# Row maximum over two PSUM banks in one VectorE instruction

## What was changed

VectorE reduces two neighbouring banks in one instruction, into two columns of `row_max`. TensorE makes the two units of a pair one behind the other, at the place where the even unit stood; the odd unit's place is left empty. It signals after the second, and ahead of the first it waits for the reduction of the pair that used the same banks.

```diff
--- before.py
+++ after.py
@@ -241,7 +241,8 @@
 
         def unit(t, n):
 
-            return [3 * t + n] if 3 * t + n < UNITS else []
+            m = 3 * t + n
+            return [m, m + 1] if m % 2 == 0 and m < UNITS else []
 
         def buf_of(b, t):
             return (13 * b.off + t) % 2
@@ -417,10 +418,12 @@
             if p == 0:
                 pe.wait_ge(d_kst[b.par][j], use(16 * SLOTS, b))
             banks = 4 if ahead else 2
-            if u >= banks:
-                pe.wait_ge(s_red, nth(UNITS, b, u - banks))
-            nc.tensor.matmul(ps[:, max_bank(u, ahead), 0:n], q_max[b.par][:, p, :, :], k_stack[b.par][0:QROWS, p, c0:c0 + n],
-                             start=True, stop=True).then_inc(s_mx, 1)
+            if u >= banks and u % 2 == 0:
+                pe.wait_ge(s_red, nth(UNITS // 2, b, (u - banks) // 2))
+            last = nc.tensor.matmul(ps[:, max_bank(u, ahead), 0:n], q_max[b.par][:, p, :, :], k_stack[b.par][0:QROWS, p, c0:c0 + n],
+                                    start=True, stop=True)
+            if u % 2:
+                last.then_inc(s_mx, 1)
 
         def pe_mrow(pe, b):
             pe.wait_ge(s_mpart, nth(1, b))
@@ -675,12 +678,13 @@
 
         def dve_red(v, b, u, ahead=False):
             j, p = divmod(u, PAIRS)
-            v.wait_ge(s_mx, nth(UNITS, b, u))
-            nc.vector.tensor_reduce(row_max[:, j, p:p + 1], ps[:, max_bank(u, ahead), 0:MAX_PART[j][1]], axis=AX.X,
+            bank = max_bank(u, ahead)
+            v.wait_ge(s_mx, nth(UNITS // 2, b, u // 2))
+            nc.vector.tensor_reduce(row_max[:, j, p:p + 2], ps[:, bank:bank + 2, 0:MAX_PART[j][1]], axis=AX.X,
                                     op=ALU.max).then_inc(s_red, 1)
 
         def dve_mpart(v, b):
-            v.wait_ge(s_red, nth(UNITS, b, UNITS - 1))
+            v.wait_ge(s_red, nth(UNITS // 2, b, UNITS // 2 - 1))
             nc.vector.tensor_reduce(neg_max[:, :], row_max[:, :, :].rearrange("q j p -> q p j"), axis=AX.X,
                                     op=ALU.max).then_inc(s_rowmax, 1)
             v.wait_ge(s_rowmax, nth(1, b))
@@ -732,7 +736,7 @@
             last.then_inc(s_vb, 1)
             v_link(v, nc.vector.tensor_copy(w_kr[L][:, 0, :], w_k[L][:, :]))
             nc.vector.tensor_tensor(w_kr[L][:, 1, :], w_k[L][:, :], w_kr[L][:, 0, :], ALU.subtract).then_inc(s_wr, 1)
-            for u in range(UNITS):
+            for u in range(0, UNITS, 2):
                 dve_red(v, b0, u, ahead=True)
             dve_mpart(v, b0)
             dve_mrow(v, b0)
@@ -742,7 +746,7 @@
                     for t in range(NKT):
                         for n in range(3):
                             if (b + 1).exists():
-                                for u in unit(t, n):
+                                for u in unit(t, n)[0:1]:
                                     dve_red(v, b + 1, u)
                         if t == NKT - 2 and (b + 1).exists():
                             dve_mpart(v, b + 1)
@@ -790,7 +794,7 @@
             pool_q(po, b, q_cur[b.par][0:QROWS, :, :, :]).then_inc(s_qcur, 1)
 
         def pool_qmax(po, b):
-            wait_then_count(po, s_mx, nth(UNITS, b - 2, UNITS - 1))
+            wait_then_count(po, s_mx, nth(UNITS // 2, b - 2, UNITS // 2 - 1))
             pool_q(po, b, q_max[b.par][:, :, :, :]).then_inc(s_qmax, 1)
 
         def pool_keys_ahead(po, L, chunks):
```

## The program it belongs to

```python
q, k, v = (split(q), split(k), split(v))          # 16 heads of 8
energy = jnp.einsum('bhqd,bhkd->bhqk', q, k) * scale
attn = jax.nn.softmax(energy, axis=-1)            # over 1601 keys
out = jnp.einsum('bhqk,bhkd->bhqd', attn, v)
```

## Where the time went without the edit

| stretch, us | PE busy | DVE busy | ACT busy | granted TensorE clock |
|---|---|---|---|---|
| 0 to 80 (first batch's preparation) | 42.15 | 46.85 | 23.94 | 0.72 |
| 200 to 320 (loop over batches, layer 0) | 119.66 | 91.34 | 95.24 | 1.00 |
| 860 to 980 (loop over batches, layer 1) | 119.69 | 91.47 | 95.28 | 1.00 |

### One profiled run, no edit

How to read it: one execution, slowest core, us unless ns; L and a number is a source line. 1 busy time by engine, 2 the same in 40 slices (tenths; PEclk the granted TensorE clock), 3 DMA queues, 4 the chain that set the end, 5 groups by cost and what they waited for, 6 DMA issues and landing times.

```text
span 1266.6 us, 37684 instructions
## 1 busy us (share of the span) xinstructions
PE 1120.0 (88%) x14181; PEld 796.5 (63%) x14182; DVE 868.6 (69%) x1768; ACT 824.3 (65%) x1198; POOL 627.9 (50%) x566
## 2 busy tenths in 40 slices
PE   5489999999999996879998499999999999995644
PEld 3157777777777773348996167777777777764523
DVE  5667777777777766883115767777777777746567
ACT  3167878878778764534443178788787788774644
POOL 4747765777667602421112657667776677401500
PEclk8589999999999997878998599999999999996566
DMA  7999799999999850010115999899999999800000
GB/s 135 136 121 130 116 132 124 124 126 117 130 119 127 103 118 1 1 43 18 50 26 62 139 128 118 132 128 120 128 116 127 122 123 129 94 3 1 1 1 17
DMA packets 143277, 116.72 MB, mean 92 GB/s; under 512 B 47568, under 2 KB 128600, under 8 KB 143192
## 3 DMA queue, kind: packets, MB, share of 16 engines
q1 hardware_dynamic: 143200, 115.68, 68.4%
HBM read 33.26 MB, written 0.52 MB: 27 GB/s over the span
## 4 chain that ended last, share of the span: by engine, by line
PE 79%; DVE 9%; SPq 4%; DMA 3%; issue 2%; ACT 2%; POOL 2%; POOLq 0%; ACTq 0%
PE ps L450 18%; PE ps L422 16%; PE ps L438 15%; PE ps L402 7%; PE ps L396 5%; PE ps L1170 4%; PE ps L1158 4%; DMA arena<-k_parts 3%; SPq L299 2%; PE ps L465 1%; PE ps L428 1%; PE ps L870 1%; SPq L289 1%; PE ps L385 1%; SPq L313 1%
## 5 line engine op out<-in xcount | busy, mean ns | idle before, releaser
L679 DVE TENSOR_REDUCE row_max<-ps 128x1 f32<-128x401 f32 (+1 forms) x1024 | 577.7, 573 | 169.3 <-PE ps L422 145.7
L598 ACT ACTIVATE probs<-ps 128x1024 f32<-128x1024 f32 (+1 forms) x416 | 425.7, 1023 | 99.2 <-PE ps L438 89.5
L422 PE MATMUL ps<-arena,q_max 96*128 96x401 bf16 (+1 forms) x1024 | 349.6, 349 | 30.6 <-DMA arena<-k_parts 22.1
L450 PE MATMUL ps<-probs,v_sb 128*18 128x128 f32 x6656 | 263.5, 276 | 0.7 <-ACT probs L598 0.7
L438 PE MATMUL ps<-q_cur,arena 98*128 98x128 bf16 (+1 forms) x3328 | 256.6, 220 | 0.0
L438 PEld LDWEIGHTS ps<-q_cur,arena 98*128 98x128 bf16 (+1 forms) x3328 | 218.3, 99 | 35.9 <-issue 5.2
L772 POOL TENSOR_TENSOR k_rest<-k_rest,k_parts 128x512 f32<-128x512 f32 (+1 forms) x128 | 123.3, 964 | 186.1 <-ACT k_rest L582 185.8
L450 PEld LDWEIGHTS ps<-probs,v_sb 128*18 128x18 f32 x6656 | 146.6, 97 | 82.5 <-issue 71.5
L422 PEld LDWEIGHTS ps<-arena,q_max 96*128 96x128 bf16 x1024 | 102.5, 101 | 143.0 <-issue 107.7
L612 POOL TENSOR_TENSOR ctx_r<-ctxT,ctx_r 128x512 fp32r<-128x512 f32 x84 | 107.0, 1275 | 135.9 <-ACT ctx_r L606 135.9
L580 ACT ACTIVATE k_parts<-ps,b_k 128x512 bf16<-128x512 f32 (+1 forms) x128 | 76.2, 595 | 98.5 <-PE ps L396 56.2
(11 more groups left out here) (239 smaller groups left out, 1150.6 us busy)
## 6 DMA issues: line engine op xcount, KB each, us to landing
arena<-k_parts SPq DMA_DIRECT2D x576, 128.0 KB, 5.2
ctxT<-in_ctx SPq DMA_DIRECT2D x96, 256.0 KB, 4.3
arena<-in_w SPq DMA_DIRECT2D x16, 256.0 KB, 2.8
arena<-k_parts SPq DMA_DIRECT2D x192, 16.2 KB, 4.1
q_compact<-q_parts SPq DMA_DIRECT2D x24, 128.0 KB, 9.6
ctxT<-in_ctx SPq DMA_DIRECT2D x32, 32.5 KB, 5.9
x_tok<-in_x SPq DMA_DIRECT2D x1, 512.0 KB, 4.1
out<-x_tok SPq DMA_DIRECT2D x8, 64.0 KB, 1.7
```

The source lines that it names most:

```text
L422: nc.tensor.matmul(ps[:, max_bank(u, ahead), 0:n], q_max[b.par][:, p, :, :], k_stack[b.par][0:QROWS, p, c0:c0 + n], start=True, stop=True) ...
L450: last = nc.tensor.matmul(ps[32 * j:32 * j + VW, PVB, 128 * s:128 * s + 128], v_sb[b.par][0:KT[t], t, p, :], probs[0:KT[t], buf_of(b, t), ...
L598: nc.scalar.activation(probs[0:KT[t], buf_of(b, t), :].rearrange("k (a c) -> k a c", a=2), SC[buf_of(b, t)][0:KT[t], :, :], ACT.Exp).then_ ...
L679: nc.vector.tensor_reduce(row_max[:, j, p:p + 1], ps[:, max_bank(u, ahead), 0:MAX_PART[j][1]], axis=AX.X, op=ALU.max).then_inc(s_red, 1)
```

## Expected

The prediction took TensorE to bound the loop over batches, waiting for the two-bank reductions. It summed 1267 us before, plus 99 us of waits over 30 batches, less 4 us in the first batches, to 1362 us, range 1315 to 1400 us.

## Measured

Run time went up by 7.0%.

The changed kernel takes 1354.59 us (median of four runs, 1351.85 to 1356.24) where the kernel before takes 1267.04 us (median of four): a ratio of 1.0696, with a 95% interval of 1.0664 to 1.0728. It is slower by 87.5 us. The profiled execution has a span of 1352.1 us, 85.5 us more than before.

What follows compares the result with a forecast made beforehand.

Steps and rivals of the forecast that it cites:

- TensorE sets the time of the loop: Loop over batches: TensorE busy 119.66 of 120 us, VectorE 91.34, so VectorE's saving of some 80 us is nearly all off the path.
- a two-bank reduction would take about 0.99 us: VectorE's reduction of 802 columns: 1.04 ns a column and 0.16 us fixed, against 1.15 us for two instructions.
- the next pair has to wait for the whole reduction: Loop: with no other pair of banks, the next pair starts 1.52 us after the start of a pair's second matmul.
- the loss would be 3.3 us a batch: Loop: TensorE's added waits at three, five and four places a batch and a few tenths more, 99 us over 30 batches.
- the way back from a reduction to the next pair: Loop: from the reduction's end to the next pair's start, put at 0.14 us of the 1.52 us.
- the forecast wait of 0.46 us: Loop, three places a batch: V and S fill 1.06 us of 1.52, and TensorE waits 0.46 us.
- the forecast 0.2: Loop, five places a batch: S and PV fill 1.29 to 1.36 us and leave TensorE a wait of 0.2 us.
- the few tenths named for the longer K: Loop, stretches with the longer K: waits of 0 to 0.1 us each, counted as a few tenths more a batch.
- the four places counted as PV and V: Loop, four places a batch: PV and V between two pairs leave TensorE a wait of 0.24 us.
- the first batch of each layer gives back 2 us: The two first batches, with four banks: VectorE's saving may give back 2 us each, 4 us in all.
- The sum of 1362 us: Whole kernel: 1267 us before, plus 99 for the loops, less 4 for the first batches; chance of slower 0.92.
- The other side: Loop: waits hide behind pauses TensorE's busy records cover, leaving only the first batches' saving, about 1262 us; chance of faster 0.05.

## Review

### Why the prediction was right, and where a term was off

The main cause of the measured outcome: the change turns two banks that were used in alternation into one buffer that is filled and emptied as a whole, so TensorE, which sets the time of the loop, waits for VectorE at nearly every pair. Two kernels with the same matmuls and the same reductions of 804 columns took 1301.51 us with one pair of banks and 1233.66 us with two: 67.9 us for the missing second buffer. (Their matmuls are 256 columns long and not 401, hence both times lie below the changed kernel's 1354.59 us.)

- That TensorE sets the time of the loop and VectorE's saving is therefore worth nothing: right. VectorE's busy time fell by 72 us (868.6 to 796.4), and the kernel became 87.5 us slower.
- That a two-bank reduction would take about 0.99 us: right, 0.993 us measured. The forecast drew it from two rows, 0.574 us for 401 columns and 1.220 us for 2 x 512. The Trainium skill, in "VectorE: DVE Perf Modes", section "The TRN2 errata", gives 120 cycles at 0.96 GHz beside one a column for reads from PSUM; an estimate from it is 0.543 us for 401 columns and 0.960 us for 802. The trace has 0.574 and 0.993 us, about 0.03 us more each; the slope agrees.
- That the next pair has to wait for the whole reduction: right. With the order of the change kept, but each bank reduced and handed back by itself, the kernel took 1288.62 us, 66 us less than the changed one. With the units at their old places and the reduction by pairs, it took 1640.98 us: the hand-over by pairs does its harm without any bunching, and the bunching that came with the change even softens it, since it leaves two stretches of other work, and not one, to cover a reduction. The Trainium skill, in "PSUM — Partial Sum Buffer", section "PSUM bank collisions raise a hardware error", says that two engines may not use one bank in the same group of 32 partitions at once, and that semaphores should guard it by bank; so these waits cannot just be left out. No run here shows a collision.
- That the loss would be 3.3 us a batch: too much, 2.86 measured. (S are the scores of a tile of keys, PV their product with the values, K and V the keys and values made for later batches; a unit is one matmul of the row maximum.) The mis-sized term is the way back from a reduction to the next pair. It was put at 0.14 us, read from a place in the kernel before where the reduction ended at 311.59 and the matmul began at 311.73; but there TensorE had K in front of that matmul:

```profile
310.93 0.96 PE L396 MATMUL ps<-ctx_r,w_kr 128*128 128x512 f32 x3
311.73 0.35 PE L422 MATMUL ps<-arena,q_max 96*128 96x401 bf16 x1
```

In the kernel after, the same K, with S behind it, holds TensorE just as long, 0.80 us:

```profile
334.89 0.96 PE L397 MATMUL ps<-ctx_r,w_kr 128*128 128x512 f32 x3
335.69 0.62 PE L441 MATMUL ps<-q_cur,arena 98*128 98x128 bf16 x8
```

So the 0.14 us was probably the end of K and not the way back. The trace of the kernel before has the right size elsewhere: a reduction ended at 331.34, and the matmul that waited for it began at 331.39. In the kernel after it is 0.05 us too (reduction done at 340.97, pair at 341.02), so one turn is 1.60 us and not 1.69. Where V and S stand between two pairs, the forecast wait of 0.46 us is 0.35 (1.25 us from unit to unit before, 1.60 from pair to pair after); for S and PV the forecast 0.2 is about 0.15 (1.45 to 1.60). In the batch that begins at 332.6 us the turn of 1.60 us sets the pace at 11 places, and 0.09 us at each is 1.0 us. In the other direction, two things were left out. The 3.3 us are the sum over three kinds of place alone (3 x 0.46 + 5 x 0.2 + 4 x 0.24); the few tenths named for the longer K are not in it, and the three places with a long K lost about 0.1 us each. And one of the four places counted as PV and V holds a K of 65 columns in place of V: it lost 0.42 us (1.17 to 1.59). That 3.3 lies as near to 2.86 as it does is thus in part luck, since these errors cancel.
- That the first batch of each layer gives back 2 us: wrong. It took the length of a lone reduction for its cost in a row. The last sixteen reductions of layer 0's first batch, and the eight that took their place:

```profile
48.10 7.78 DVE L679 TENSOR_REDUCE row_max<-ps 128x1 f32<-128x401 f32 x16 [2.67 <-PE ps L422]
```

```profile
47.92 7.75 DVE L683 TENSOR_REDUCE row_max<-ps 128x2 f32<-128x802 f32 x8 [2.53 <-PE ps L423]
```

In a row, two one-bank reductions cost VectorE no more than one over two banks. That batch's row maximum was done at 55.70 us and not 55.91; in layer 1 the time from the batch's first reduction to its last fell from 19.8 to 19.6 us.
- The sum of 1362 us lies 7 us above the measured 1354.59 us: 13 us too much for the loops (99 forecast, 85.7 measured), less 4 us of savings in the first batches that did not come, and less the 2 us by which the medians (87.5) differ more than the profiled executions (85.5).
- The other side, that the waits would hide behind pauses that TensorE's busy records cover: it fell. The busy records do cover part of the waits (TensorE counts as busy for 115.26 of 120 us), but the waits are real: the batches became longer by 2.86 us.

### What to carry to other kernels

Before two instructions are merged into one that works on two buffers, count the buffers that are left for the other engine: two banks handed over together are a single buffer, and the cost is a closed chain (fill, hand over, empty, hand back) whose length can be added up from the trace before. If the engine that sets the time has less other work than that chain is long, it waits the difference each turn, whatever the other engine saves. Take the hand-over from a place where the waiting engine has nothing else left to do, and the cost of an instruction from a row as it will stand, not from its length alone. A repeating, constant idle time on one engine, with the wait on the other, was its mark here.

### What the runs showed that was not expected

- A one-bank reduction costs VectorE less than its length when the next one is ready. With the order of the change and one-bank reductions, two of them take 1.06 us together (mean length 0.570 us each), so the second starts about 0.49 us after the first. The two-bank instruction, at 0.99 us, then saves 0.07 us a pair, and not the 0.16 us that the two lengths suggest; in the long row of a first batch (7.78 against 7.75 us) it saves next to nothing.
- Moving the units back to their old places cost 286 us more: in the old order only one stretch of work, such as V at 0.44 us, stands between a pair's second unit and the next pair.
- The clock had no part in it: the granted clock in the stretch of the loop from 200 to 320 us is 1.00 (2.4 GHz) before and after, even though TensorE waits at nearly every pair.
